# A decoder layer with routed experts: GpSimd sends the routed rows before it spreads k

## The chip, the cores and the metric

One core of a Trainium2 chip runs the whole kernel. The metric is the device time of one execution in microseconds (us).

## The reference, cut to what matters

x is 32 sequences of 128 tokens of 128 features, all float32. Three blocks follow one another, each added to x after a layer norm without weights (`ln`):

```python
x = x + self_attention(ln(x))       # 16 heads of 8, rotary q and k, causal window of 32, out projection
x = x + cross_attention(ln(x), ctx) # 16 heads of 8, biases on q, k, v, o; window of the last 16 context rows
h = ln(x)
probs = softmax(h @ gate_w)                       # 8 experts
topw, topi = top_k(probs, 2); topw /= topw.sum()
for e in range(8):
    x += combine[:, e] * (gelu(h @ w1[e]) @ w2[e])  # 128 -> 512 -> 128
```

The kernel computes an expert only for the tokens routed to it: it sends each token's normed row twice, once per chosen expert, to a table in HBM ordered by expert, reads that table in blocks of 128 rows, and sends the results back.

## The kernel before, in words

A tile is one sequence (128 tokens, one per partition). x stays in SBUF throughout. All queues are written out by hand: for each engine a function `*_step(h, c)` issues what that engine does in step c, and `attend` (L260) emits the steps of the self-attention and then those of the cross-attention (c = -5 to 37), a part of them as a hardware loop of four steps a turn (`TURN`; in the cross stage c = 8 to 23, so that c = 8, 12, 16 and 20 begin a turn). Engines meet only through counting semaphores. Each step works on several tiles at different stages: in cross step c the scores of tile c+1, q and k of tile c+2, xn (the normed input) of tile c+4, the statistics of tile c+5, the values and att of tile c, the output projection of tile c-1, the normed row xn3 of the third block of tile c-2, and the routing of tiles c-3 to c-6.

In a step of the cross stage:

- TensorE (`pe_step`, L365): masks into the scores bank (L390), scores (L399, after POOL's spread), q and k (L418, L420), transposition of att (L428), subtraction of the row maxima from the scores in PSUM (L443, after VectorE's L700), routing products (L778, L784, L787), output projection (L453), transposition of the probabilities (L512), values (L469), transpositions of xn3 (L477) and xn (L483), probabilities times values (L502).
- ScalarE (`act_step`, L517): moves q and k out of PSUM with their biases (L554, L555), exponentials (L545), copies out of PSUM, row copies for the routing (L815).
- VectorE (`dve_step`, L688): maxima of the scores (L700), x plus projection (L656), xn (L667) and xn3 (L671), then the routing arithmetic, then the statistics (L719 to L731) and att (L739, L742). The routing goes by pairs of tiles: even steps choose the experts (L845, L868 to L878), odd steps place the rows (L851 to L908).
- GpSimd, called POOL (`pool_step`, L610): **the spread**, k_heads = k times a head mask, 128 x 512 (L622), which waits for q and k of tile c+2 (`s_qk`) and for the scores of tile c+1 (`s_scores`), since these read the old k_heads; **the sends** of the routed rows of tile c-6 (`route_pool`, L826: a wait for the slots and one for the filled rows, then two indirect DMAs at L836, one per chosen expert); the addition of the output bias to x of tile c+4 (L629, after xn of that tile); and rstd from the variance (L640, L643, after VectorE's L731).

POOL's queue is in that order: spread, sends, bias addition, rstd. What the sends write is read only after the attention stages; within them `s_sent` is waited for by ScalarE (L813) and VectorE (L894) before a row buffer is filled again, four tiles later. The two calls at the end of `pool_step` (L644 to L646) send the last tiles, from c = 32 on.

Of the kernel before, what the change touches and what calls it, by code (L numbers as in the profile page):

```python
# [9 lines left out]
B = 32  # L10
# [71 lines left out]
def build(nc, x_in, ctxT_in, consts_in, wself_in, wcross_in, cols_in, rows_in, gate_in, w1_in, w2_in, out):  # L82
# [5 lines left out]
    with ctx:  # L88
# [6 lines left out]
        def sem(name):  # L95
            return ctx.enter_context(nc.semaphore(name))
# [109 lines left out]
        s_scores, s_max, s_shifted = sem("scores_made"), sem("max_made"), sem("scores_shifted")  # L206
# [23 lines left out]
        def cv(at, n):  # L230
            return consts[:, at:at + n]

        def x_of(n):
            return x[:, bass.ts(n, P)]
# [42 lines left out]
        def runs(h, c, lead):  # L277

            return not isinstance(h, int) or 0 <= c + lead < B

        def wait(eng, s, value):

            if not isinstance(value, int) or value > 0:
                eng.wait_ge(s, value)

        def plain(eng):

            eng.sem_inc(s_plain, 1)
# [60 lines left out]
        def attention(kind):  # L349
            base = B * kind  # L350
            own = kind == 0
# [5 lines left out]
            def exists(h, c, lead):  # L357

                return not isinstance(h, int) or 0 <= base + c + lead < 2 * B

            def folds_bias(h, c):

                return not own and isinstance(h, int) and c == FIRST
# [246 lines left out]
            def pool_step(h, c):  # L610
                def count(lead):
                    return TURN * h + (c + lead + base)
                if folds_bias(h, c):
                    nc.gpsimd.wait_ge(s_bvo_sb, 1)
                    nc.gpsimd.tensor_tensor(rows[:, P:2 * P], rows[:, P:2 * P], bv_out[:, :], ALU.add).then_inc(s_bias, 1)
                    nc.gpsimd.wait_ge(s_bias, 1)
                if runs(h, c, 2):

                    n = count(2)
                    nc.gpsimd.wait_ge(s_qk, n + 1)  # L620
                    wait(nc.gpsimd, s_scores, 2 * n)
                    nc.gpsimd.tensor_tensor(k_heads[:, :, BLK:], qk[:, 1:2, :].to_broadcast([P, G, P]),  # L622
                                            cv(C_HEAD, G).unsqueeze(2).to_broadcast([P, G, P]), ALU.mult).then_inc(s_spread, 1)
                if not own and (not isinstance(h, int) or c <= B):
                    route_pool(h, c, [c - 6])
                yield
                if not own and runs(h, c, 4):
                    nc.gpsimd.wait_ge(s_xn, count(4) + 1)
                    nc.gpsimd.tensor_tensor(x_of(TURN * h + (c + 4)), x_of(TURN * h + (c + 4)), rows[:, P:2 * P], ALU.add).then_inc(s_bo, 1)  # L629
                yield  # L630
                if runs(h, c, 5) or (not own and runs(h, c, -1)):

                    n = count(5)
                    both = 1 if own else 2
                    nc.gpsimd.wait_ge(s_mv, n + 1)
                    if exists(h, c, 4):
                        wait(nc.gpsimd, s_xn, n)
                    if not own and runs(h, c, -2):
                        nc.gpsimd.wait_ge(s_xn3, TURN * h + (c - 1))
                    nc.gpsimd.tensor_tensor(var_eps[:, 0:both], mean_var[:, 0:both, 1:2].squeeze(2),  # L640
                                            eps[:, 0:1].to_broadcast([P, both]), ALU.add).then_inc(s_ve, 1)
                    nc.gpsimd.wait_ge(s_ve, n + 1)
                    nc.gpsimd.tensor_tensor(rstd[:, 0:both], var_eps[:, 0:both], minus_half[:, 0:1].to_broadcast([P, both]), ALU.pow).then_inc(s_rstd, 1)  # L643
                if not own and isinstance(h, int) and c >= B and c % 2 == 0:  # L644

                    route_pool(h, c, [c - 5] if c == B else [c - 6, c - 5])  # L646
# [41 lines left out]
            def dve_step(h, c):  # L688
# [45 lines left out]
                if runs(h, c, 0):  # L734
# [7 lines left out]
                    nc.vector.tensor_tensor(att[:, :].rearrange("p (h d) -> p h d", d=HD), heads[:, :, 0:HD],  # L742
                                            inv_sum[:, :, :].to_broadcast([P, HEADS, HD]), ALU.mult).then_inc(s_att, 1)
            return pe_step, act_step, pool_step, dve_step

        def n_is_first(n):
# [79 lines left out]
        def route_pool(h, c, tiles):  # L826

            for tile in tiles:
                if isinstance(h, int) and not 0 <= tile < B:
                    continue  # L830
                t = tile % 4
                nc.gpsimd.wait_ge(s_slot, TURN // 2 * h + tile // 2 + 1)
                nc.gpsimd.wait_ge(s_rows, TURN * h + tile + 1)
                plain(nc.gpsimd)
                for k in range(TOPK):
                    nc.gpsimd.indirect_dma_start(out=sent, out_offset=bass.IndirectOffsetOnAxis(ap=slot_u[:, t, k:k + 1], axis=0),  # L836
                                                 in_=row[:, t, k, :], in_offset=None).then_inc(s_sent[t], 16)
# [353 lines left out]
```

## Time and profile before

| | before |
|---|---|
| median of 3 runs | 618.08 us (614.03 to 618.09) |
| the profiled execution | 615.71 us, its span 613.9 us |
| TensorE / weight loads | 507.1 us (83%) / 417.4 us (68%) |
| VectorE | 397.6 us (65%) |
| ScalarE | 325.8 us (53%) |
| POOL | 288.1 us (47%), of it spread 66.6 us (64 x 1041 ns), sends 64.2 us (64 x 1004 ns) |

The span falls into self-attention (until about 180 us), cross-attention with routing (until about 445 us, the first send at 262.77 us), the experts (from about 450 us) and the addition of the results. In a window from 300 to 384 us, in the middle of the cross stage, TensorE is busy for 73.99 of 84 us, ScalarE 63.83, VectorE 62.45 and POOL 57.43, at a granted clock of 1.00. Shares of the whole span say little on one step. An instruction's duration is from its start to its end as recorded; an engine may start one before the end of the one ahead.

### The profile page before, as it was taken

What the parts mean: (1) busy time and instruction counts of PE and PEld (TensorE: products, weight loads), DVE (VectorE), ACT (ScalarE), POOL (GpSimd) and SP (SyncE); (2) the same over time, 40 slices, a digit from 0 to 9 for tenths busy, and PEclk for the clock granted to TensorE, in tenths of its full rate; (3) what the DMA queues carried; (4) which work ended last, traced back from release to release, by engine and by line L of the source; (5) the groups of instructions that cost most, each with busy time, mean ns of one, the idle gap of its engine ahead of it and who ended that gap; (6) DMA issues with size and microseconds to landing.
All of it is one profiled execution on the core that took longest, in us unless ns stands there. A gap on an engine that the chain in (4) does not pass through costs nothing.

```text
span 613.9 us, 31878 instructions
## 1 busy us (share of the span) xinstructions
PE 507.1 (83%) x12013; PEld 417.4 (68%) x12013; DVE 397.6 (65%) x1346; ACT 325.8 (53%) x947; POOL 288.1 (47%) x385
## 2 busy tenths in 40 slices
PE   2788999999988778888888888897179999999920
PEld 1576777777766556666666666665079999999920
DVE  4567877887876434667777777765536666666624
ACT  1456566656655655677777778774223433333400
POOL 3323223322323333367676676666615555555523
PEclk9999999999999988999999999998579999999975
DMA  9600000000000000011101101000222222222149
GB/s 257 246 4 5 0 0 0 0 0 0 0 1 5 11 11 12 12 30 40 32 26 35 31 26 41 30 29 31 84 54 72 68 70 69 68 62 74 51 136 280
DMA packets 38661, 30.77 MB, mean 50 GB/s; under 512 B 5037, under 2 KB 35887, under 8 KB 38336
## 3 DMA queue, kind: packets, MB, share of 16 engines
q1 hardware_dynamic: 22608, 15.42, 8.4%
q0 software_dynamic: 4320, 8.53, 4.2%
q10 hardware_dynamic: 11664, 5.88, 4.0%
q8 instruction: 47, 0.77, 0.6%
q14 instruction: 22, 0.18, 0.1%
HBM read 18.58 MB, written 11.68 MB: 49 GB/s over the span
## 4 chain that ended last, share of the span: by engine, by line
PE 64%; issue 13%; DVE 11%; DMA 3%; ACT 3%; POOL 2%; SPq 2%; DVEq 1%; ACTq 1%; POOLq 0%
PE p_scores L987 10%; PE p_probsT L512 8%; PE p_scores L399 6%; PE p_att_bank L502 6%; PE p_att_bank L996 5%; PE p_v_bank L996 5%; PE p_scores L390 3%; PE p_scores L443 3%; PE p_v_bank L469 2%; ACT probsT L538 2%; PE p_att_bank L453 2%; PE p_qk L412 2%; DVE shift L700 2%; PE p_v_bank L483 2%; SPq L340 2%
## 5 line engine op out<-in xcount | busy, mean ns | idle before, releaser
L622 POOL TENSOR_TENSOR k_heads<-qk,consts 128x512 f32<-128x512 f32 x64 | 66.6, 1041 | 148.7 <-DVE qk L686 103.2
L1072 POOL DMA_INDIRECT expert_results<-weighted,result_at x71 | 75.8, 1067 | 69.1 <-DVE weighted L1060 42.9
L700 DVE TENSOR_REDUCE shift<-p_scores 128x8 bf16<-128x512 f32 x128 | 82.6, 685 | 36.5 <-PE p_scores L399 35.8
L538 ACT COPY probsT<-p_probsT 128x512 f32<-128x512 f32 x128 | 75.3, 589 | 38.4 <-PE p_probsT L512 37.7
L512 PE MATMUL p_probsT<-consts,probs 128*128 128x128 f32 x512 | 80.4, 281 | 4.9 <-ACT probsT L538 4.0
L1036 ACT ACTIVATE hidden<-p_scores 128x512 f32<-128x512 f32 x71 | 42.4, 597 | 78.7 <-PE p_scores L987 59.0
L545 ACT ACTIVATE probs<-p_scores 128x512 f32<-128x512 f32 x128 | 77.6, 607 | 2.3 <-PE p_scores L443 2.3
L987 PE MATMUL p_scores<-gotT,w_now 128*128 128x128 f32 x568 | 77.0, 280 | 0.1
L836 POOL DMA_INDIRECT sent_rows<-row,slot_u x64 | 64.2, 1004 | 15.9 <-issue 12.5
L987 PEld LDWEIGHTS p_scores<-gotT,w_now 128*128 128x128 f32 x568 | 70.6, 196 | 0.6 <-ACT gotT L1039 0.5
L599 ACT COPY values<-p_v_bank 32x128 f32<-32x128 f32 x256 | 68.2, 266 | 2.2
L512 PEld LDWEIGHTS p_probsT<-consts,probs 128*128 128x128 f32 x512 | 59.8, 144 | 10.9 <-issue 10.5
L502 PE MATMUL p_att_bank<-values,probsT 128*32 128x36 f32 x4096 | 53.6, 202 | 11.1 <-issue 10.8
L399 PE MATMUL p_scores<-k_heads,qk 32*32 32x256 f32 x2048 | 55.3, 387 | 8.1 <-issue 5.8
L502 PEld LDWEIGHTS p_att_bank<-values,probsT 128*32 128x32 f32 x4096 | 44.7, 111 | 21.3 <-issue 12.8
L1051 DVE COPY w_now<-w 128x512 f32 x71 | 30.3, 427 | 31.0 <-PE p_scores L987 25.6
L656 DVE TENSOR_TENSOR x<-x,p_att_bank 128x128 f32 (+1 forms) x64 | 18.4, 287 | 46.4 <-PE p_att_bank L453 46.3
L562 ACT COPY attT<-p_att_bank 128x128 f32<-128x128 f32 x64 | 17.0, 265 | 58.1 <-PE p_att_bank L428 54.8
L643 POOL TENSOR_TENSOR rstd<-var_eps,minus_half 128x2 f32<-128x2 f32 (+1 forms) x70 | 44.7, 638 | 5.5
L667 DVE TENSOR_SCALAR xn<-x,mean_var,rstd 128x128 f32 (+1 forms) x64 | 43.1, 673 | 5.7 <-POOL rstd L643 4.9
L443 PE MATMUL p_scores<-shift,minus_ident_bf 128*128 128x256 bf16 x256 | 43.4, 280 | 3.6 <-DVE shift L700 3.5
L996 PE MATMUL p_att_bank<-w_now,hidden 128*128 128x128 f32 x288 | 38.3, 276 | 0.4 <-ACT hidden L1036 0.4
(133 smaller groups left out, 980.3 us busy)
## 6 DMA issues: line engine op xcount, KB each, us to landing
got<-sent_rows ACTq DMA_DIRECT2D x71, 66.0 KB, 1.8
w<-w_in SPq DMA_DIRECT2D x2, 2048.0 KB, 12.1
back<-expert_results SPq DMA_DIRECT2D x16, 256.0 KB, 5.0
ctxT<-ctxT_in SPq DMA_DIRECT2D x32, 64.0 KB, 2.1
out<-x SPq DMA_DIRECT2D x8, 256.0 KB, 4.0
x<-x_in SPq DMA_DIRECT2D x4, 448.0 KB, 9.4
expert_results<-weighted,result_at POOLq DMA_INDIRECT x71, 2.4
sent_rows<-row,slot_u POOLq DMA_INDIRECT x64, 2.4
```

The lines of the kernel that those rows point to most:

```text
L399: mm = nc.tensor.matmul(p_scores[j * BLK:(j + 1) * BLK, r * G:(r + 1) * G, 0:WIN], qk[r * BLK:(r + 1) * BLK, 0, j * BLK:(j + 1) * BLK], k_ ...
L502: mm = nc.tensor.matmul(p_att[j * BLK:(j + 1) * BLK, r * VROW:(r + 1) * VROW], probsT[:, 4 * (r // HALF) + 2 * ks + r % HALF, j * BLK:(j + ...
L512: mm = nc.tensor.transpose(p_probsT[:, i * P:(i + 1) * P], probs[:, half, ks, r * G:(r + 1) * G, :].rearrange("p g k -> p (g k)"), ident)
L538: nc.scalar.copy(probsT[:, 4 * half:4 * half + 4, :], p_probsT[:, :].rearrange("p (m q) -> p m q", q=P)).then_inc(s_pT, 1)
L545: nc.scalar.activation(probs[:, half, :, :, :].rearrange("p s h k -> p h s k"), p_scores[:, half * 8:half * 8 + 8, 0:WIN].rearrange("p h ( ...
L599: a = nc.scalar.copy(values[lo:lo + BLK, slot, 1:, :, g, 0:HD], p_v[lo:lo + BLK, :].rearrange("p (b r d) -> p b r d", b=NBLK, d=HD))
L622: nc.gpsimd.tensor_tensor(k_heads[:, :, BLK:], qk[:, 1:2, :].to_broadcast([P, G, P]), cv(C_HEAD, G).unsqueeze(2).to_broadcast([P, G, P]), ...
L700: nc.vector.tensor_reduce(shift[:, half * 8:half * 8 + 8], p_scores[:, half * 8:half * 8 + 8, 0:WIN], AX.X, ALU.max).then_inc(s_max, 1)
L836: nc.gpsimd.indirect_dma_start(out=sent, out_offset=bass.IndirectOffsetOnAxis(ap=slot_u[:, t, k:k + 1], axis=0), in_=row[:, t, k, :], in_o ...
L987: mm = nc.tensor.matmul(p_hidden[half][:, f * P:(f + 1) * P], w1_now[:, half, f * P:(f + 1) * P], gotT[:, half, :], start=True, stop=True)
L996: mm = nc.tensor.matmul(p_y[half], hidden[:, half, f * P:(f + 1) * P], w2_now[:, half, f * P:(f + 1) * P], start=(f == 0), stop=(f == FC - 1))
L1072: nc.gpsimd.indirect_dma_start(out=results, out_offset=bass.IndirectOffsetOnAxis(ap=result_at[:, slot:slot + 1], axis=0), in_=weighted[:, ...
```

## The change

POOL's step is put in another order in cross steps 6 to 32 (in steps 6 to 29 there is a spread to pass): the sends first, behind a wait for the scores of tile c+1, then the spread with its own waits as before, then the rest. The sends, the spread and all other instructions are the same.

```diff
@@ pool_step
+                if not own and (not isinstance(h, int) or 6 <= c <= B):
+                    if runs(h, c, 1):
+                        nc.gpsimd.wait_ge(s_scores, 2 * count(1) + 2)
+                    route_pool(h, c, [c - 6])
                 if runs(h, c, 2):
 
                     n = count(2)
@@
                     wait(nc.gpsimd, s_scores, 2 * n)
                     nc.gpsimd.tensor_tensor(k_heads[:, :, BLK:], qk[:, 1:2, :].to_broadcast([P, G, P]),
                                             cv(C_HEAD, G).unsqueeze(2).to_broadcast([P, G, P]), ALU.mult).then_inc(s_spread, 1)
-                if not own and (not isinstance(h, int) or c <= B):
-                    route_pool(h, c, [c - 6])
                 yield
```

`count(2)` is `count(1) + 1`, so the added wait and the spread's wait for `s_scores` have the same value.

## Rows read from the trace of the kernel before

**Rows 1.** Waits, 300 to 384 us: who <- for whom: us in total, times, longest.

```profile
POOL var_eps L640 <- DVE mean_var L731: 15.0, 13, 1.3
POOL k_heads L622 <- ACT qk L555: 4.1, 9, 0.9
...
DVE x L656 <- PE p_att_bank L453: 15.6, 13, 1.3
```

**Rows 2.** Chain of waits, 338 to 358 us: start, us, what.

```profile
345.71 0.69 DVE shift L700
...
347.66 0.09 DVE x L656
...
351.66 0.05 DVE att L742
```

**Rows 3.** TensorE in the step of rows 4: start, us, engine, line, what [idle <- releaser].

```profile
337.58 0.81 PE L399 MATMUL p_scores<-k_heads,qk 32*32 32x256 f32 x32
...
339.32 0.33 PE L428 MATMUL p_att_bank<-consts,att 128*128 128x128 f32 x1 [0.28 <-DVE att L742]
```

**Rows 4.** POOL in one step, in order of time.

```profile
332.72 0.72 POOL L643 TENSOR_TENSOR rstd<-var_eps,minus_half 128x2 f32<-128x2 f32 x1
333.64 1.04 POOL L622 TENSOR_TENSOR k_heads<-qk,consts 128x512 f32<-128x512 f32 x1 [0.20 <-ACT qk L555]
334.85 1.06 POOL L836 DMA_INDIRECT sent_rows<-row,slot_u  x1 [0.17 <-issue]
336.21 0.96 POOL L836 DMA_INDIRECT sent_rows<-row,slot_u  x1 [0.30 <-DVE xn L667]
337.19 0.46 POOL L629 TENSOR_TENSOR x<-x,rows 128x128 f32 x1
```

**Rows 5.** VectorE in the same step, in order of time.

```profile
335.44 0.49 DVE L667 TENSOR_SCALAR xn<-x,mean_var,rstd 128x128 f32 x1
335.69 0.34 DVE L671 TENSOR_SCALAR xn<-x,mean_var,rstd 128x128 f32 x1
...
336.24 0.17 DVE L890 TENSOR_SCALAR ratio<-ratio 128x2 f32<-128x2 f32 x1
...
336.64 0.39 DVE L898 TENSOR_TENSOR row<-row,ratio 128x2 f32<-128x2 f32 x1
...
337.27 0.42 DVE L906 TENSOR_SCALAR result_no<-result_no 128x4 f32<-128x4 f32 x1
```

**Rows 6.** Two self-attention steps, spread and xn, in order of time.

```profile
20.01 0.34 DVE L667 TENSOR_SCALAR xn<-x,mean_var,rstd 128x128 f32<-128x128 f32 x1
20.17 1.08 POOL L622 TENSOR_TENSOR k_heads<-qk,consts 128x512 f32<-128x512 f32 x1 [2.62 <-DVE qk L686]
...
45.84 1.04 POOL L622 TENSOR_TENSOR k_heads<-qk,consts 128x512 f32<-128x512 f32 x1 [2.77 <-DVE qk L686]
45.88 1.08 DVE L667 TENSOR_SCALAR xn<-x,mean_var,rstd 128x128 f32 x1
```

**Rows 7.** Lines, 300 to 384 us: count | busy us, mean ns | idle before.

```profile
L906 DVE TENSOR_SCALAR result_no<-result_no 128x4 f32<-128x4 f32 x6 | 2.9, 475 | 0.0
L901 DVE TENSOR_TENSOR mine<-place,onehot 128x32 f32<-128x32 f32 x6 | 2.8, 461 | 0.0
...
L878 DVE TENSOR_TENSOR onehot<-consts,top_atf 128x32 bf16<-128x32 f32 x7 | 2.2, 316 | 0.2
```

**Rows 8.** VectorE in step 29, in order of time.

```profile
413.79 0.19 DVE L901 TENSOR_TENSOR mine<-place,onehot 128x32 f32<-128x32 f32 x1
...
414.12 0.16 DVE L906 TENSOR_SCALAR result_no<-result_no 128x4 f32<-128x4 f32 x1
```

**Rows 9.** POOL after the spreads have ended, 419 to 424 us.

```profile
421.96 1.03 POOL L836 DMA_INDIRECT sent_rows<-row,slot_u  x1 [0.19 <-issue]
```

**Rows 10.** Step 16, first of a loop turn: rstd and xn3.

```profile
325.89 0.72 POOL L643 TENSOR_TENSOR rstd<-var_eps,minus_half 128x2 f32<-128x2 f32 x1
...
329.36 0.34 DVE L671 TENSOR_SCALAR xn<-x,mean_var,rstd 128x128 f32 x1
```

## The prediction

> **What bounds the kernel now.** The change touches 24 steps of the cross-attention stage (c = 6 to 29 in the code's counting; the first send, at 262.77 us, is c = 6) and nothing else, so I read that stretch (about 262 to 412 us of the span of 613.9) and left the rest alone. I read the waits first, then the chain of waits through one step, then the instructions of GpSimd (POOL) and VectorE (DVE) side by side.
>
> The waits say who is late [rows 1]. POOL stood idle 15.0 us for the mean and variance that VectorE makes, and 4.1 us for q and k: POOL is not what the step waits for. VectorE has one real gap in a step, 1.2 us before it adds the attention result to x (L656), because it waits for TensorE's projection L453. The chain [rows 2] shows the circle that sets the step: VectorE takes the maxima (L700, until 346.40), TensorE subtracts them and projects, VectorE resumes with L656 at 347.66 and then runs without a stop through xn, the routing arithmetic, the statistics and att (L742, 351.66) into the next L700. So in the steady part (steps 8 to 25) **whatever lengthens VectorE between L656 and L742 lengthens the step**, about 6.3 to 6.7 us long. TensorE is nearly as full: from xn3 (L671, 336.03) it runs almost without a stop to the transposition of att, where it waits only 0.28 us [rows 3]; that is its slack behind xn3.
>
> **What POOL does in a step now** [rows 4]. rstd ends at 333.44; call that R. The spread of k runs at R+0.2 to R+1.24, the two sends of routed rows at R+1.41 to 2.47 and R+2.77 to 3.73, the bias addition L629 at R+3.75 to 4.21. Then POOL waits for the statistics. VectorE in the same step [rows 5]: xn at R+2.0, xn3 at R+2.25 to 2.59, the small L890 at R+2.8, L906 at R+3.83. So today the spread lies wholly on the stretch in which VectorE reads scores from PSUM or stands still. That cover is what the change gives away.
>
> **The cost of the two overlapping engines.** The self-attention steps show it [rows 6]. The spread starts at 45.84 and takes 1.04; xn starts 0.04 later and takes 1.08 instead of 0.34, ending 0.08 after the spread. At 20.01 xn starts 0.16 before the spread, takes its 0.34, and the spread takes 1.08. So VectorE's SBUF-to-SBUF tensor_scalar and POOL's spread do not run together; a head start of 0.16 wins, a late start loses until the spread is over and 0.08 us more. The bias addition does the same to the routing: L906 takes 0.42 and ends 0.04 after L629 (the send at 336.21 does it to L898, 0.39 us here). Over the six placing steps between 300 and 384 us L906 means 475 ns and L901 461 ns, against 0.16 and 0.19 in the last step, which has no bias addition and whose sends fall elsewhere [rows 7, 8]. That is 0.3 + 0.3 = 0.6 us of stall in each such odd step now.
>
> The Trainium skill, "SBUF — State Buffer", section "Who interferes with whom", says that such a VectorE instruction and a GpSimd instruction lock each other out for the whole instruction, the first to issue winning. The trace agrees on who wins, but not on the price: by that rule a blocked xn would need its full 0.34 us after the spread, 0.26 more than [rows 6] show, and my sum below would be 8 x 0.26 = 2.1 us higher. The measured row decides.
>
> **The change part by part.**
> 1. The wait for scores (c+1) is not a new wait: the spread had the same threshold. In most steps it is satisfied before R: in [rows 3] those scores end at 338.39, and rstd follows only after VectorE's statistics and 0.72 us for itself. Cost 0. Only in steps 6, 7 and 29, where TensorE runs later, do they end a little after R, and there POOL had idle time before the spread that covers it.
> 2. The sends move ahead. After an rstd with no spread behind it, a send starts 0.19 after it [rows 9]; so the first runs R+0.2 to 1.26, the second R+1.54 to 2.50. Both conditions of the sends (slots, rows) were met steps before. Nobody waits for these rows within the stretch, so that they land 1.2 us earlier is worth 0. The SP queue is not touched; POOL's DMA queue carries the same 48 sends.
> 3. The spread now starts at R+2.52 and ends at R+3.56, 2.3 us later than before. What waits for it is TensorE's scores L399, at 337.58 = R+4.14 [rows 3], a little earlier in even steps; some 0.4 us of slack, cost 0.
> 4. The bias addition falls at R+3.6 to 4.07, practically where it was; POOL's total work is equal. rstd stays set by the statistics.
> 5. VectorE under the moved spread, steady odd steps (seven: 13 to 25). xn3 (dispatched R+2.25) has a head start of 0.27 over the spread and passes. L890 (R+2.8) is shut out until R+3.64 instead of ending at 2.97: +0.6. In exchange, L898 and L901 no longer fall on the second send and L906 no longer on the bias addition: -0.6. L898 may meet the start of the bias addition: +0.05. Net **+0.05 x 7 = 0.35 us**. The bounds: L890 not shut out, -0.6; L890 losing to the bias addition too, +0.45.
> 6. Even steps (10, 14, 18, 22, 24, 26, 28): xn3 passes; the cast L875 naturally ends after R+3.6; L878 still meets the bias addition. Net 0 (bounds -0.15 to +0.2 each: L878 means 316 ns over seven steps [rows 7], against 0.19 in those that meet nothing).
> 7. The steps in which VectorE comes later after R: the loop's first step costs it extra register work, so that xn3 starts at 329.36 = R+2.75 with R = 326.61 [rows 10]. Eight steps (8, 9, 11, 12, 16, 20, 27, 29) have it more than R+2.5. There the spread (R+2.52) has the head start: xn3 ends at R+3.64 to 3.72 instead of about 3.1, +0.6. TensorE waits for xn3 and has 0.28 of slack (+0.32); VectorE's own path loses 0.6 less a routing stall that no longer falls, +0.2 to +0.55. I take +0.38: **8 x 0.38 = 3.0 us**. Bounds: 0 (the spread waits after all) and 8 x 0.9.
> 8. Early steps 6 and 7: their xn is natural at R+3; +0.1 together.
>
> Sum: 0.35 + 3.0 + 0.1 = +3.4 us. Against the profiled execution's own time, 615.71, that is 619.1; the median of the three runs, 618.08, lies 2.4 above that execution, so I put the forecast for a median at **620 us**, half of that in.
>
> **The rivals.**
> - *xn3 loses everywhere (slower).* The second send ends at R+2.50, and what xn meets there may push xn3's real access behind the spread in every step. For it: the margin is 0.02 to 0.1 us, and xn at 335.44 already took 0.49 because of a send. Against: in [rows 6] a start of 0.16 ahead was enough. It decides once xn3's access comes after R+2.52. xn3 then ends at R+3.64 in all steps, 1.07 later; less TensorE's 0.28, +0.8 in each. All 22 steps from 8 on: +17.6, 633 us. In only half the steps: +9 to +10, 625 to 627.
> - *The stalls simply vanish (faster).* If the spread does not shut out so small an instruction as L890 (2 elements a partition) or the routing after it, the 0.6 of today's odd steps goes and nothing takes its place: 11 x 0.6 = -6.6, with the even steps' 0.15 -8, less the late xn3 +3: 610 to 611 us. Against: L906 with 4 elements is held up today, and the stall of L901 shows it for two-input ones.
> - *Scores wait for the spread (slower).* If the sends start 0.2 later than I say or the spread is held by xn3, it ends at R+4 and L399 with it; then POOL is in the circle: +0.3 to +0.5 a step, +7 to +12, 623 to 628. For it: slack is only 0.4; against: scores have a further 0.3 before L700 needs them.
> - *No change at all*: what is lost in point 7 lies in slack; 616 to 618.
>
> **How the numbers follow.** Forecast as worked 0.50 (616 to 623), no change 0.15, stalls vanish 0.09, xn3 late in half the steps 0.12, everywhere 0.07, scores late 0.07. One per cent, 6.2 us, is what a measurement tells from nothing here; the runs before spread by 4 us. Faster by over 1%: 0.08, all of it from the stalls vanishing. Slower by over 1%: 0.12 + 0.07 + 0.07 and 0.02 from the top of the forecast, 0.28. Within: 0.64. The range 613 to 628 leaves out the vanishing stalls at the bottom and xn3 late everywhere at the top, 0.16 together, and holds the rest, point 7 at its upper bound (8 x 0.9 = 7.2) too.
>
> **What would show it.** In the profile after: the first send 0.2 after rstd and the spread about 2.5 after it; POOL's idle time before the spread gone; L890 near 0.7 to 0.8 us with L906 and L901 back to 0.16 to 0.2; xn3 (L671) at 0.9 to 1.1 in about eight steps and not in the others; L399 not released by the spread; the stretch 262 to 412 about 3 us longer, VectorE still between L656 and L742 without a stop. xn3 near 1 us in every step, or TensorE's scores released by POOL, would make me wrong on the slow side; L890 at 0.16 on the fast side.

## The result and the profile after

The changed kernel takes 643.46 us (median of 10 runs, 638.52 to 649.38) against 617.92 us (10 runs of the kernel before): **ratio 1.041, 95% interval 1.037 to 1.046, 25.5 us slower.** The forecast was 620 us, within 613 to 628: the direction of its small loss was right, the size was not, and the time lies outside its range. The profiled execution after took 646.64 us, its span is 644.8. Line numbers below POOL's moved block are larger by two, the spread's by four: the spread is L626, the sends L838, xn L669, xn3 L673, the small tensor_scalar L892, the statistics' L731 is L733.

The groups of instructions from 300 to 380 us, first before, then after (count | busy us, mean ns | idle before):

```profile
L667 DVE TENSOR_SCALAR xn<-x,mean_var,rstd 128x128 f32 x12 | 4.8, 398 | 0.3
L671 DVE TENSOR_SCALAR xn<-x,mean_var,rstd 128x128 f32 x12 | 4.8, 400 | 0.0
```
```profile
L669 DVE TENSOR_SCALAR xn<-x,mean_var,rstd 128x128 f32 x10 | 12.3, 1232 | 0.3
L673 DVE TENSOR_SCALAR xn<-x,mean_var,rstd 128x128 f32 x10 | 3.3, 334 | 0.0
L892 DVE TENSOR_SCALAR ratio<-ratio 128x2 f32<-128x2 f32 x5 | 1.1, 214 | 0.0
L903 DVE TENSOR_TENSOR mine<-place,onehot 128x32 f32<-128x32 f32 x5 | 1.0, 193 | 0.0
```

In 80 us there are ten steps instead of twelve. xn, not xn3, has become long: 1232 ns in the mean, against 398. L901 of before (L903 now) is back to 193 ns, as point 5 said (461 in [rows 7]).

One odd step after, POOL and then VectorE (start, us, engine, line; [rows 4, 5] are its counterpart):

```profile
347.90 0.72 POOL L645 TENSOR_TENSOR rstd<-var_eps,minus_half 128x2 f32<-128x2 f32 x1
348.87 1.06 POOL L838 DMA_INDIRECT sent_rows<-row,slot_u  x1 [0.25 <-issue]
350.23 0.96 POOL L838 DMA_INDIRECT sent_rows<-row,slot_u  x1 [0.30 <-issue]
351.21 1.05 POOL L626 TENSOR_TENSOR k_heads<-qk,consts 128x512 f32<-128x512 f32 x1
352.56 0.46 POOL L631 TENSOR_TENSOR x<-x,rows 128x128 f32 x1 [0.30 <-DVE xn L669]
```
```profile
350.61 1.75 DVE L669 TENSOR_SCALAR xn<-x,mean_var,rstd 128x128 f32 x1
352.28 0.33 DVE L673 TENSOR_SCALAR xn<-x,mean_var,rstd 128x128 f32 x1
...
352.83 0.22 DVE L892 TENSOR_SCALAR ratio<-ratio 128x2 f32<-128x2 f32 x1
```

With R = 348.62 POOL does what the forecast said, to 0.1 us: sends at R+0.25 and R+1.61, spread at R+2.59 (forecast 0.2, 1.54, 2.52). But xn, which starts at R+1.99, 0.60 us ahead of the spread, ends at R+3.74, 0.10 after the spread: 1.4 us later than its natural 0.34 would have it. xn3 and all the routing come behind.

TensorE waits for it. The waits from 300 to 380 us, before and after (us in total, times, longest):

```profile
DVE x L656 <- PE p_att_bank L453: 14.7, 12, 1.3
...
PEld p_v_bank L477 <- DVE xn L671: 5.9, 12, 0.7
```
```profile
DVE x L658 <- PE p_att_bank L453: 17.6, 10, 2.4
PEld p_v_bank L477 <- DVE xn L673: 13.2, 10, 1.8
```

That is 0.49 us a step before and 1.32 after. A turn of four steps took 25.9 us before (R = 333.44 to 359.36) and takes 30.7 after (348.62 to 379.28), 1.2 a step. In the same four steps xn ends 1.25, 1.75, 1.43 and 1.26 us later after its R, 1.4 in the mean. In the even ones it starts late (R+2.81 and 3.65) and takes 1.22 and 0.49 us, for VectorE has first waited longer for TensorE (L658, up to 2.4 us), but there too it ends 0.09 us behind the spread. From R of step 6 to R of step 29 it is 150.0 us before (259.52 to 409.53) and 176.2 after (262.46 to 438.70). The other 4.7 us by which the two profiled spans differ lie outside the changed steps, 2.9 of them ahead of step 6, where both kernels issue the same; one execution of a kernel is that much off another.

TensorE also shows a lower clock. The stretches 262 to 300 and 300 to 380 us, before and then after (busy us of PE, PEld, DVE, ACT, POOL, each with its count; granted clock; DMA share; GB/s):

```profile
262.00:300.00 38.00, 33.64 (x1006) 24.58 (x1006) 27.27 (x121) 28.03 (x87) 25.91 (x36) 1.00 0.12 36
300.00:380.00 80.00, 70.19 (x2050) 51.46 (x2050) 59.25 (x248) 60.60 (x185) 54.70 (x75) 1.00 0.10 30
```
```profile
262.00:300.00 38.00, 30.16 (x806) 22.40 (x809) 25.81 (x97) 22.98 (x71) 21.89 (x29) 0.89 0.11 30
300.00:380.00 80.00, 65.69 (x1781) 49.87 (x1773) 56.45 (x213) 51.38 (x160) 45.80 (x63) 0.88 0.08 26
...
340.00:343.00 3.00, 3.00 (x28) 2.55 (x14) 1.34 (x3) 1.25 (x4) 2.01 (x3) 0.50 0.00 0
343.00:350.00 7.00, 6.17 (x178) 4.83 (x177) 4.54 (x20) 5.60 (x18) 4.21 (x6) 0.99 0.09 29
```

The 0.88 is made of stretches at the full 2.4 GHz level and of stretches at the 1.2 GHz level (0.50 from 340 to 343 us). Ahead of this one TensorE stood idle for 1.69 us, until 337.31, for xn3; the clock fell between 339 and 340. Whether that costs anything is asked below.

### The profile page after: what moved, and what is told of

Read it like the earlier page. It is cut to its first block, busy times and chain, and to the rows that moved or that the text cites. A ratio compares the mean times of both kernels' runs of the same rounds, so it can differ in the third digit from the quotient of the medians.

```text
span 644.8 us, 31911 instructions
## 1 busy us (share of the span) xinstructions
PE 523.6 (81%) x12013; PEld 433.6 (67%) x12013; DVE 413.6 (64%) x1346; ACT 326.0 (51%) x947; POOL 288.5 (45%) x385
## 4 chain that ended last, share of the span: by engine, by line
PE 66%; issue 13%; DVE 10%; DMA 3%; ACT 2%; POOL 2%; SPq 1%; DVEq 1%; ACTq 1%; POOLq 0%
PE p_scores L989 10%; PE p_probsT L512 8%; PE p_scores L399 7%; PE p_att_bank L502 6%; PE p_att_bank L998 5%; PE p_v_bank L998 5%; PE p_scores L443 3%; PE p_scores L390 3%; PE p_v_bank L469 2%; PE p_qk L412 2%; PE p_att_bank L453 2%; ACT probsT L538 2%; DVE xn L673 2%; PE p_v_bank L483 2%; PE p_qk L418 2%
## 5 line engine op out<-in xcount | busy, mean ns | idle before, releaser
L626 POOL TENSOR_TENSOR k_heads<-qk,consts 128x512 f32<-128x512 f32 x64 | 67.0, 1048 | 136.1 <-DVE qk L688 106.2
L512 PE MATMUL p_probsT<-consts,probs 128*128 128x128 f32 x512 | 83.5, 289 | 4.7 <-ACT probsT L538 3.8
L838 POOL DMA_INDIRECT sent_rows<-row,slot_u x64 | 64.3, 1004 | 24.5 <-issue 19.8
L512 PEld LDWEIGHTS p_probsT<-consts,probs 128*128 128x128 f32 x512 | 63.6, 151 | 10.2 <-issue 9.9
L399 PE MATMUL p_scores<-k_heads,qk 32*32 32x256 f32 x2048 | 60.0, 427 | 7.7 <-issue 6.1
L669 DVE TENSOR_SCALAR xn<-x,mean_var,rstd 128x128 f32 (+1 forms) x64 | 61.0, 954 | 5.0 <-POOL rstd L645 4.3
L658 DVE TENSOR_TENSOR x<-x,p_att_bank 128x128 f32 (+1 forms) x64 | 18.4, 287 | 56.4 <-PE p_att_bank L453 56.3
L642 POOL TENSOR_TENSOR var_eps<-mean_var,eps 128x2 f32<-128x2 f32 (+1 forms) x70 | 13.6, 194 | 81.1 <-DVE mean_var L733 59.1
L443 PE MATMUL p_scores<-shift,minus_ident_bf 128*128 128x256 bf16 x256 | 45.3, 294 | 2.2 <-DVE shift L702 1.8
```

What stands on the lines that cost most here:

```text
L399: mm = nc.tensor.matmul(p_scores[j * BLK:(j + 1) * BLK, r * G:(r + 1) * G, 0:WIN], qk[r * BLK:(r + 1) * BLK, 0, j * BLK:(j + 1) * BLK], k_ ...
L443: mm = nc.tensor.matmul(p_scores[:, r * G:(r + 1) * G, 0:WIN], minus_ident_bf[:, :], shift[:, r * G:(r + 1) * G].unsqueeze(2).to_broadcast ...
L512: mm = nc.tensor.transpose(p_probsT[:, i * P:(i + 1) * P], probs[:, half, ks, r * G:(r + 1) * G, :].rearrange("p g k -> p (g k)"), ident)
```

## The experiments

**Theory A**: POOL's spread shuts VectorE's normalisations out where the new order puts it. It was sharpened on the way to **A2**, which did not hold in full: VectorE is shut out while a send runs *and* the next POOL instruction stands queued behind it, and is served neither in the send nor between the two. **Theory B**: POOL is late, because its sends wait for scores, and is in the circle. **Theory C**: the clock makes a large part of the loss. **Theory A3**: only the place of the spread counts, queued or not.

All ratios are to the kernel before on the same chip.

| kernel | us | ratio (95% interval) |
|---|---|---|
| changed | 643.46 | 1.041 (1.037 to 1.046) |
| changed, no wait for scores | 636.43 | 1.028 (1.023 to 1.033) |
| changed, spread waits for xn | 634.93 | 1.027 (1.020 to 1.033) |
| changed, spread waits for xn and xn3 | 625.22 | 1.009 (1.006 to 1.013) |
| changed, TensorE filled | 642.49 | 1.036 (1.032 to 1.041) |
| changed, increments ahead of the spread | 642.31 | 1.041 (1.034 to 1.048) |
| changed, tiny addition and a wait ahead of the spread | 622.58 | 1.010 (1.006 to 1.014) |
| send, spread, send | 620.76 | 1.009 (1.006 to 1.013) |
| changed, spread of 64 columns | 630.68 | 1.023, one run |
| changed, spread of 16 columns | 614.50 | 0.996 (0.993 to 1.000) |
| before, spread at the time of xn | 627.79 | 1.021 (1.015 to 1.027) |
| before, bias addition between spread and sends | 613.59 | 0.996 (0.993 to 0.998) |
| before, bias addition ahead of the spread | 615.05 | 0.999 (0.996 to 1.003) |

### The added wait alone

```diff
-                    if runs(h, c, 1):
-                        nc.gpsimd.wait_ge(s_scores, 2 * count(1) + 2)
                     route_pool(h, c, [c - 6])
```

> The changed kernel without its added wait for the scores of tile c+1 (the sends do not need it). Theory A, the lock: xn (L669), dispatched 2.0 us after rstd, falls into the end of the second send and then behind the spread, and ends at rstd + 3.7 in every step, whatever the sends wait for; the wait costs at most 0.3 us in every second step, so the time stays within 4 us of the changed kernel's 643. Theory B, POOL is late: in every second step the first send starts 0.55 to 0.69 us after rstd instead of 0.25, because it waits for scores that TensorE makes late, and POOL is then in the circle; without the wait 10 us or more come back (633 or less).

636.43 us: 7 less than the changed kernel (8 by the two ratios), more than the 4 that A allowed and less than the 10 that B asked for. The step is hardly shorter: its turn of four from R = 348.08 to 378.28 takes 30.2 us against 30.7, and in the odd steps xn still starts at R+1.98 to 2.00 and ends at R+3.68. From step 6 to step 29 its profile has 170.6 us against 176.2; the first four of these steps have 2.0 of that difference. Another 5.7 us of the difference of the profiled spans (633.5 against 644.8) lie ahead of step 6, where the kernels are the same. B as the main cause falls. The wait itself costs something, 1.3% by the two ratios and less by the steps; how much is not settled, but "cost 0" was wrong.

### The spread behind xn, and behind xn3

```diff
+                    if not own and (not isinstance(h, int) or 6 <= c <= B) and runs(h, c, 4):
+                        nc.gpsimd.wait_ge(s_xn, count(4) + 1)
+                    # second kernel: also
+                        nc.gpsimd.wait_ge(s_xn3, TURN * h + (c - 1))
                     nc.gpsimd.tensor_tensor(k_heads[:, :, BLK:], ...)   # the spread
```

> The changed kernel, with the spread also waiting for xn of tile c+4 (which the bias addition behind it waits for anyway). Theory A: xn can no longer stand behind the spread; it takes 0.35 to 0.6 us again (the second send may still hold it for 0.25), the step falls from 7.6 to about 6.6 us and the whole to 618 to 628 us. Theory B: POOL gets one more wait and is later still; 643 us or more. If xn3 (L673) now stands behind the spread instead, it takes about 1.3 us and only a part comes back (630 to 638).

> As the kernel whose spread waits for xn, and it waits for xn3 of tile c-2 as well. Theory A: neither normalisation stands behind the spread; what is left is L892 (the small tensor_scalar) behind it in the odd steps, 0.6 us paid for by the routing stalls that go, and the scores L399, which now come close to the end of the spread (rstd + 3.7 against 4.1): 618 to 628 us. If this is clearly faster than with xn alone, xn3 was the one that lost there. Theory B: slower than 643.

Behind xn only, 634.93 us; behind both, 625.22. Two added waits on POOL, the engine that theory B calls late, take back most of the loss (1.041 to 1.009, some 20 of the 25.5 us). B is out. A step of each shows the mechanism. First the kernel that waits for xn alone, an even step:

```profile
351.29 0.96 POOL L840 DMA_INDIRECT sent_rows<-row,slot_u  x1 [0.30 <-issue]
...
351.51 0.34 DVE L671 TENSOR_SCALAR xn<-x,mean_var,rstd 128x128 f32 x1
351.76 2.05 DVE L675 TENSOR_SCALAR xn<-x,mean_var,rstd 128x128 f32 x1
352.27 1.05 POOL L628 TENSOR_TENSOR k_heads<-qk,consts 128x512 f32<-128x512 f32 x1
353.27 0.46 POOL L633 TENSOR_TENSOR x<-x,rows 128x128 f32 x1
```

then the kernel that waits for both, an odd step:

```profile
340.70 0.96 POOL L842 DMA_INDIRECT sent_rows<-row,slot_u  x1 [0.30 <-issue]
...
341.17 0.52 DVE L673 TENSOR_SCALAR xn<-x,mean_var,rstd 128x128 f32 x1
341.42 0.34 DVE L677 TENSOR_SCALAR xn<-x,mean_var,rstd 128x128 f32 x1
341.92 1.03 POOL L630 TENSOR_TENSOR k_heads<-qk,consts 128x512 f32<-128x512 f32 x1 [0.26 <-DVE xn L677]
341.97 1.01 DVE L896 TENSOR_SCALAR ratio<-ratio 128x2 f32<-128x2 f32 x1
```

In both a normalisation starts 0.47 us into the second send. Where the spread cannot be queued yet (second fence), it is served as the send ends, 0.52 us after its start. Where xn releases the spread while xn3 is on (first fence: xn ends at 351.85), xn3 waits out the send, the spread and the bias addition, and takes 2.05 us, though it started 0.51 us ahead of the spread.

That is not so in every step. In most of the same kernel's odd steps xn3 starts 0.64 us into the send and 0.34 ahead of a spread that is released just as well, and passes; the small L894 is caught instead:

```profile
344.70 0.35 DVE L675 TENSOR_SCALAR xn<-x,mean_var,rstd 128x128 f32 x1
345.04 1.05 POOL L628 TENSOR_TENSOR k_heads<-qk,consts 128x512 f32<-128x512 f32 x1
345.25 1.29 DVE L894 TENSOR_SCALAR ratio<-ratio 128x2 f32<-128x2 f32 x1
```

So a spread queued behind a running send does not always win; what decides between the two steps stays open.

### Is it the clock?

Four matmuls into an unused part of p_qk, ahead of TensorE's wait for xn3:

```diff
+                if not own and (not isinstance(h, int) or 6 <= c < B - 2):
+                    nc.tensor.wait_ge(s_qk, count(2) + 1)
+                    for _ in range(4):
+                        nc.tensor.matmul(p_qk[:, 2 * P:3 * P], wq, ident, start=True, stop=True)
                 if not own and runs(h, c, -2):
```

> The changed kernel with four extra 128x128 float32 matmuls (into an unused part of p_qk, result not used) ahead of TensorE's wait for xn3 in steps 6 to 29, where TensorE stands idle 1.7 us in odd steps and 0.6 in even ones. Theory C, the clock has a large share of the loss: TensorE's granted clock, 0.88 between 300 and 380 us against 1.00 before, returns to 0.97 or more, the matmuls of the even steps get back to their durations (L399 0.81 instead of 1.3 us) and the whole falls by 3 to 10 us, to 633 to 640, in spite of about 1 us of extra work in a step. Theory A alone, with the clock a bystander: no gain, or 2 to 8 us slower for the extra work.

```profile
262.00:300.00 38.00, 32.28 (x803) 24.49 (x790) 26.43 (x91) 23.16 (x70) 21.73 (x29) 1.00 0.11 29
300.00:380.00 80.00, 70.18 (x1897) 54.07 (x1898) 61.93 (x223) 50.63 (x160) 45.70 (x64) 1.00 0.10 26
```

The granted clock is 1.00 and the time 642.49 us, 1 us from the changed kernel's (ratio 1.036 against 1.041, their intervals overlap); xn still takes 1.62 to 1.92 us in every step of the turn. A turn of four takes 30.4 us (R = 341.91 to 372.31) against 30.7. The filling costs little itself, for TensorE still waits for xn3 behind it:

```profile
PE p_v_bank L481 <- DVE xn L677: 7.0, 11, 0.8
```

So theory C, which asked for 633 to 640, falls: the clock fell because TensorE waited for VectorE, and giving it back, with the filling's own work in the account, brings about 0.1 us a step, no gain that stands clear of the noise.

### A gap between send and spread

First eight semaphore increments on POOL ahead of the spread, then, as those made no gap, a tiny addition and a wait for it:

```diff
+                        for _ in range(8): plain(nc.gpsimd)              # first kernel, steps 6 to 29
...
+                        nc.gpsimd.tensor_tensor(gap[:, :], eps[:, :], eps[:, :], ALU.add).then_inc(s_gap, 1)
+                        nc.gpsimd.wait_ge(s_gap, TURN * h + (c - 5))     # second kernel, the same steps
                     nc.gpsimd.tensor_tensor(k_heads[:, :, BLK:], ...)
```

> The changed kernel with eight semaphore increments (nobody waits for them) between the sends and the spread: the same instructions and waits, only an empty gap of about 0.3 us or more on POOL. Theory A2: VectorE is served in the gap, xn ends at rstd + 2.6 and not 3.74 in nearly every step, xn3 right behind it; L892 still stands behind the spread: 622 to 632 us, near the kernel whose spread waits for xn3 (625.2). Theory A3, the spread is simply in the wrong place and shuts out whatever VectorE has to do then: no better than 638, or worse for the longer POOL step.

642.31 us, and xn as in the changed kernel, 1.75 us in the odd steps. But this decides nothing: POOL's queue ran the increments while the send was still on, and the spread starts 0.02 us after it as ever:

```profile
345.61 0.96 POOL L841 DMA_INDIRECT sent_rows<-row,slot_u  x1 [0.30 <-issue]
...
345.99 1.75 DVE L672 TENSOR_SCALAR xn<-x,mean_var,rstd 128x128 f32 x1
346.59 1.06 POOL L629 TENSOR_TENSOR k_heads<-qk,consts 128x512 f32<-128x512 f32 x1
```

> The changed kernel with one tiny addition (one element a partition) on POOL between the sends and the spread, and a wait for it: the spread cannot be queued behind the running send, and POOL has two gaps. Theory A2 (handover without a gap): VectorE is served before the spread, xn ends at rstd + 2.4 to 2.7 in place of 3.74: 622 to 632 us. Theory A3 (the place of the spread alone decides): xn is still shut out until the spread ends, 640 us or more.

**622.58 us, ratio 1.010.** This is the decisive run: POOL has one instruction more, the same order, and the spread stands even later in the step (R+2.87 against 2.59), yet 19 us come back (1.041 to 1.010):

```profile
342.05 0.96 POOL L843 DMA_INDIRECT sent_rows<-row,slot_u  x1 [0.30 <-issue]
...
342.43 0.34 DVE L674 TENSOR_SCALAR xn<-x,mean_var,rstd 128x128 f32 x1
342.69 0.35 DVE L678 TENSOR_SCALAR xn<-x,mean_var,rstd 128x128 f32 x1
343.02 0.21 POOL L629 TENSOR_TENSOR gap<-eps 128x1 f32<-128x1 f32 x1
343.24 0.16 DVE L897 TENSOR_SCALAR ratio<-ratio 128x2 f32<-128x2 f32 x1
343.31 1.04 POOL L631 TENSOR_TENSOR k_heads<-qk,consts 128x512 f32<-128x512 f32 x1
```

xn starts 0.38 us into the second send, exactly as in the changed kernel (350.23, 350.61), and takes its 0.34. Theory A3 falls. A turn of four takes 26.6 us (R = 340.44 to 367.05), against 30.7 and 25.9.

But A2 is not what these rows show either. The tiny addition itself stood queued behind the send (it starts 0.01 us after it), and xn was not served in the gap: it ended at 342.77, while the send ran until 343.01. What the run shows is that with the 128x512 spread right behind the send xn is shut out, and with a 128x1 instruction there it is not.

### The spread between the two sends

```diff
-                    route_pool(h, c, [c - 6])
+                    route_pool(h, c, [c - 6], [0])
...                   # the spread, as in the changed kernel
+                if not own and (not isinstance(h, int) or 6 <= c <= B):
+                    route_pool(h, c, [c - 6], [1])
```

> The changed kernel with only the first of the two sends ahead of the spread and the second behind it. Theory A2, the loss is a handover without a gap: xn (or xn3) is held by the end of the second send and the spread takes the access 0.02 us later, before VectorE is served. Here the spread runs from rstd + 1.3 to 2.4, xn (dispatched at 2.0) is held until 2.45, 0.1 us late, and served in the gap before the second send: 616 to 624 us, xn about 0.45. Theory A3, any send ahead of the spread costs what both do: half of the loss, about 631 us.

620.76 us, as A2 said and not A3 (631). The spread runs from R+1.31 to 2.36 in the odd steps; xn from R+1.99 ends at R+2.46, is 0.47 us long and passes before the second send (R+2.53).

### A shorter spread

The spread of steps 6 to 29 with `width` 16 or 64 in place of 128 columns, all else as in the changed kernel.

> The changed kernel with the spread of steps 6 to 29 cut to 16 of its 128 columns (the other columns of k_heads keep old values, so the attention's result is not the reference's). The order and all waits stay. Theory A2: xn is held only until the second send and the short spread (about 0.2 us) are over, xn 0.6 to 0.8 us; L892 and the routing meet no spread; the bias addition moves ahead of L908: 610 to 620 us, at or below the kernel before. A theory in which the place of the sends itself costs (their DMA traffic, the POOL queue): still 635 or more.

> The changed kernel with the spread of steps 6 to 29 cut to 64 of its 128 columns (the rest of k_heads keeps old values; not the reference's result). It takes about 0.55 us. Theory A2 (VectorE stands behind send and spread): in odd steps xn, dispatched at rstd + 2.0, ends behind the spread, at about rstd + 3.2, 1.2 us long. Theory A4 (what holds xn there is the full spread's size, since with 16 columns xn at 2.0 took its 0.34): xn takes 0.34 here too. By one look the time is 620 to 632 us in the first case, 612 to 620 in the second.

With 16 columns (128x64, 0.30 us) 614.50 us, just below the kernel before; with 64 (128x256, 0.62 us), 630.68. So the loss hangs on the spread and its size, and the place of the sends by itself shows no cost here; both kernels also leave POOL less to do, and the attention's result is not the reference's. But xn did not do what I expected of it in either: with 16 columns it takes 0.35 to 0.36 in most of the steady odd steps, and with 64 it is released at the send's end and xn3 is caught instead:

```profile
357.37 0.96 POOL L839 DMA_INDIRECT sent_rows<-row,slot_u  x1 [0.30 <-issue]
357.74 0.68 DVE L670 TENSOR_SCALAR xn<-x,mean_var,rstd 128x128 f32 x1
358.34 1.13 DVE L674 TENSOR_SCALAR xn<-x,mean_var,rstd 128x128 f32 x1
358.35 0.63 POOL L627 TENSOR_TENSOR k_heads<-qk,consts 128x256 f32<-128x256 f32 x1
358.92 0.46 POOL L632 TENSOR_TENSOR x<-x,rows 128x128 f32 x1
```

A2 in its strict form (VectorE is never served between two POOL instructions without a gap) is therefore not right: here xn ends 0.09 us behind the send, beside a spread that is recorded 0.02 us behind it. In the order of the size of what stands behind the send, xn from R+1.98 takes 0.34 us (128x1), 0.35 (128x64), 0.67 (128x256) and 1.75 (128x512). What makes it so stays open.

### The overlap put into the kernel before

```diff
+                    if not own and (not isinstance(h, int) or 6 <= c < B - 2):
+                        nc.gpsimd.wait_ge(s_res, count(-1) + 1)
                     nc.gpsimd.tensor_tensor(k_heads[:, :, BLK:], ...)
```

> The kernel before (spread first, sends behind it), with the spread also waiting for x plus projection of the same step (L656), so that it starts at about the time of xn with no send ahead of it. Theory A (the overlap of spread and normalisation is the loss): xn or xn3 takes 1.0 to 1.4 us in each of the steps 6 to 29, and 0.6 to 0.8 us a step come on top: 628 to 638 us, without the change's order. If it takes a send running ahead of the spread to shut xn out (A2 in its strict form), the time stays at 616 to 622.

627.79 us, ratio 1.021: the overlap costs without any send ahead. A turn takes 28.2 us (R = 309.06 to 337.28) against 25.9. POOL comes later too in this kernel, but between 300 and 380 us VectorE never waits for its rstd. Here the head start works as in [rows 6]: xn has 0.23 us and takes 0.34, xn3 starts 0.02 us after the spread and takes 1.09.

```profile
353.07 0.34 DVE L669 TENSOR_SCALAR xn<-x,mean_var,rstd 128x128 f32 x1
353.30 1.04 POOL L624 TENSOR_TENSOR k_heads<-qk,consts 128x512 f32<-128x512 f32 x1 [2.04 <-DVE x L658]
353.32 1.09 DVE L673 TENSOR_SCALAR xn<-x,mean_var,rstd 128x128 f32 x1
```

### The bias addition at another place

The bias addition out of VectorE's routing, into the stretch in which VectorE reads PSUM or waits:

```diff
+                if not own and runs(h, c, 3):
+                    nc.gpsimd.wait_ge(s_xn, count(3) + 1)
+                    ...  # x of tile c+3 plus bias: between spread and sends, or ahead of the spread
-                if not own and runs(h, c, 4):
-                    nc.gpsimd.wait_ge(s_xn, count(4) + 1)
-                    ...  # x of tile c+4 plus bias, behind the sends
```

> The kernel before (spread first), with the bias addition of tile c+3 between spread and sends in place of that of tile c+4 behind the sends. Lock theory: the bias addition then runs at rstd + 1.4 to 1.9, ahead of xn, and no longer holds L906 (0.3 us in each odd step) or L878; the second send moves 0.5 us later and may hold L906 in its place: between -6 us and 0 against the kernel before. A theory in which POOL's length or order does not matter to VectorE: no change within 1 us.

> The kernel before, with the bias addition of tile c+3 ahead of the spread (at rstd + 0.1) in place of that of tile c+4 behind the sends. As in the kernel that has it between spread and sends (ratio 0.9955), neither it nor the spread meets VectorE's SBUF work: 610 to 615 us, ratio 0.990 to 0.998; worse than that kernel if the spread, now at rstd + 0.6 to 1.7, comes too near to xn.

Between spread and sends: 613.59 us, ratio 0.9955 (0.9928 to 0.9982), half a per cent below the kernel before and clear of the noise. Of the stalls of [rows 7] (475, 461, 316 ns) little or nothing is left:

```profile
L906 DVE TENSOR_SCALAR result_no<-result_no 128x4 f32<-128x4 f32 x6 | 1.3, 219 | 0.0
L901 DVE TENSOR_TENSOR mine<-place,onehot 128x32 f32<-128x32 f32 x6 | 1.2, 192 | 0.0
L878 DVE TENSOR_TENSOR onehot<-consts,top_atf 128x32 bf16<-128x32 f32 x6 | 1.1, 192 | 0.2
```

The odd steps of a turn are 0.45 us shorter than before, but the even ones about 0.15 longer (R = 332.67 to 358.00, 25.3 us against 25.9); why was not looked into, and it leaves less than half of the 6 us that the lock theory allowed at most.

Ahead of the spread, 615.05 us, 0.9994 (0.9955 to 1.0032): no difference that shows, and not separated from the other either.

## Why the prediction was wrong, point by point

- *What bounds the kernel.* Right: whatever lengthened VectorE between L656 and L742 lengthened the step, and so did what TensorE waited for at L477. The chain held, and the 0.28 us of slack [rows 3] fit: xn ended 1.4 us later in the mean of a turn, the step grew by 1.2. The step's length was read a little wrong: the four steps from R = 333.44 take 6.51, 5.94, 6.75 and 6.72 us, not 6.3 to 6.7.
- *Point 1, the added wait costs 0.* Wrong by a small size: without it the ratio is 1.028 instead of 1.041, the turn 30.2 us instead of 30.7. In every second step after, the first send starts 0.55 to 0.69 us after rstd and not 0.25, because the scores come late after a long step; the profile of before did not have that.
- *Points 2, 3 and 4, the times on POOL.* Right to 0.1 us for sends and spread in the odd steps; in the even ones the added wait makes them 0.3 to 0.5 later. The bias addition waits for xn and starts at R+3.94, not 3.6. That nobody waits for the rows, and that the scores do not wait for the spread, held too: nowhere in the stretch after did L399 wait for POOL.
- *Points 5 and 6, xn3 and, ahead of it, xn pass because they start 0.27 us and more before the spread.* **This is the step that failed.** The rule of the head start came from [rows 6], where POOL was idle before the spread, and it holds there and in the run that puts the overlap into the kernel before (0.23 us was enough). Beside a running send with the spread right behind it, it does not hold: xn lost with 0.60 us ahead and took 1.75 us instead of 0.34. These two points were put at +0.35 us in all; the changed steps together took 26.2 us more. I had the rows that warned of it: [rows 5] show xn held to 0.49 us by a send.
- *The exchange in the odd steps.* L901 fell to 193 ns as said; L892 is 0.21 us and not 0.7, as it now comes after the spread altogether.
- *Point 7, eight late steps at +0.38.* The sum of +3.4 is near what the order costs where the spread does not stand right behind the sends: the kernel with the tiny addition is at 1.010 (0.006 to 0.014 of 616.32 us is 4 to 9 us). That is luck. In that kernel the late step 20 takes 6.67 us against 6.72 before, where I had put +0.38, and steps 17 and 18, where I had put nothing, are 0.3 us longer each. Some 19 us more, 1.041 less 1.010 of 618, come of the spread right behind the send.
- *The rival that held.* "xn3 loses everywhere", given 0.07 and 633 us, was the right place. It was xn and not xn3, so the delay was 1.4 us a step and not 1.07, and the step 1.2 longer (0.1 of it from the added wait) and not 0.8; over the 24 changed steps that makes 643. Its point of decision was stated right ("what xn meets in the second send may push its access behind the spread"), and its chance was far too low.
- *The page cited in point "the cost of the two overlapping engines".* The Trainium skill, "SBUF — State Buffer", section "Who interferes with whom", says the first to issue holds the shared ports. By that rule xn (350.61) should have passed the spread (351.21); it did not, and the run with the tiny addition shows that it matters what stands right behind the send. On the price the measurements stand by [rows 6]: shut-out instructions end 0.03 to 0.10 us after POOL's, not a whole duration later.

## What to carry to other kernels

Before moving work on GpSimd, lay its new interval over VectorE's queue. Over PSUM reads and waits it was free here (L700 took 685 ns before and after); over VectorE's SBUF-to-SBUF work, when that is on the circle, it can cost its own length and more (xn 1.75 us against a spread of 1.05). Trust a head start of VectorE only where the trace has GpSimd idle at that moment. Where a large instruction would follow right behind an indirect DMA, try a wait for a tiny instruction between the two, or another order: that was worth 3% here (1.041 to 1.010). Eight semaphore increments made no gap.

## What was not expected of the hardware

- VectorE's tensor_scalar that started 0.38 us into an indirect send took 0.34 us when a 128 x 1 GpSimd instruction stood behind the send, and 1.75 us when a 128 x 512 one did.
- With the same queue, but 128 x 64 in place of 128 x 512, it mostly took 0.35 in the odd steps; with 128 x 256, 0.66 to 0.68. An instruction that started 0.64 us into the send, 0.34 ahead of the 128 x 512 one, passed. Why the size of an instruction that has not yet started matters was not settled: the recorded starts on GpSimd may be late, or it may take the access before its recorded start. No run here tells these apart.
- TensorE's granted clock could be brought from 0.88 to 1.00 over the stretch with hidden matmuls, without a gain clear of the noise (1.036 against 1.041).
